# A four-layer graph network on one core: every layer as unsplit float32 in four column tiles, with rows laid out as (feature quarter, node)

### What is the reference?

```python
h = jnp.maximum(_layernorm(x, axis=-1), 0.0)
# layer 0: attention over the graph, 16 heads of 64
q = h @ wq.T + bq;  k = h @ wk.T + bk;  v = h @ wv.T + bv
q2 = (q @ wiq.T + biq).reshape(N, H, D).transpose(1, 0, 2)   # k2, v2 likewise
scores = jnp.einsum('hnd,hmd->hnm', q2, k2) * scale + mask[None]
out = jnp.einsum('hnm,hmd->hnd', jax.nn.softmax(scores, axis=-1), v2)
x = x + out.transpose(1, 0, 2).reshape(N, OUT_F) @ wo.T + bo
# layer 1: h @ W1s.T + bias, W1s scattered from 1536 edge weights (96 x 96 corner)
# layer 2: A2 @ (h @ W.T + b), A2 the normalised adjacency
# layer 3: A3 @ (relu(A3 @ (h @ W1) + b1) @ W2) + b2, 1024 -> 256 -> 1024
```

### Which lines change?

All layers multiply unsplit float32 in four column tiles; the split copies of weights and activations are gone, and the ring of chunks has twelve places. The order of the weights becomes q, k, iq, ik, v, iv, o, W, so the scores are made during v. From v on, a layer's weights stay resident and are gone through once for each group of 32 nodes (`group_pass`). Rows of x are (feature quarter, node of the group) on 128 partitions; norm statistics of the quarters are joined by a small matmul (`spread_stats`). The residual and the later biases are summed in PSUM by matmuls. The norms between o, W and W1 run by node group, between pieces of other groups' passes. `keep_busy` is gone between layers.

```diff
-TILED = LAYERS[:5]
-RAW_RING = 6
-SPLIT_RING = 5
-KEEP_BUSY = (8, 8, 8)
+SEQ = ["q", "k", "iq", "ik", "v", "iv", "o", "W"]
+RING = 12
+MB = MID // Q
...
+            def row_tile(acc, z, g, kt, w, width, start, stop):
+
+                for qr in range(Q):
+                    last = mm(acc[32 * qr:32 * qr + 32, :], z[:, kt, 32 * g:32 * g + 32],
+                              w[:, width * qr:width * (qr + 1)], start, stop)
+                return last
...
+            def group_pass(name, g, z, kts, acc, done, fresh=False, z_ready=None):
+
+                for kt in kts:
+                    p = place(name, kt // TPC)
+                    if g == 0 and kt % TPC == 0:
+                        wait_raw(pe, p)
+                    if z_ready:
+                        z_ready(kt)
+                    last = row_tile(acc, z, g, kt, weight_tile(p, kt % TPC), FB, fresh and kt == 0, kt == KT - 1)
...
+            def values(g):
+
+                for pair in range(2):
+                    for qr in range(Q):
+                        for odd in range(2):
+                            r = 2 * pair + odd
+                            last = mm(ps[DH * odd:DH * odd + DH, 4 + qr, pair * N:(pair + 1) * N],
+                                      v2[32 * qr:32 * qr + 32, g, DH * r:DH * r + DH],
+                                      probs_t[32 * qr:32 * qr + 32, r, g, :], g == 0 and pair == 0, g == G - 1)
...
+            def aggregate(layer, g):
+
+                pe.wait_ge(ev(f"as{layer}"), g + 1)
+                for j in range(2):
+                    for qr in range(Q):
+                        last = mm(ps[:, 4 + qr, j * N:(j + 1) * N], u[32 * qr:32 * qr + 32, g, j * P:(j + 1) * P],
+                                  a_s[32 * qr:32 * qr + 32, g, :], g == 0 and j == 0, g == G - 1)
...
+            group_pass("o", 0, h_t, range(KT), x_ps(0), "o_mm", z_ready=z_after_attention)
+            group_pass("o", 1, h_t, range(0, 3), x_ps(1), "o_mm")
+            spread_stats(1, 0)
+            group_pass("o", 1, h_t, range(3, 8), x_ps(1), "o_mm")
+            first_bias(0)
+            u1_turn(0)
+            group_pass("o", 2, h_t, range(0, 2), x_ps(2), "o_mm")
+            graph_layer(0)
...
+            group_pass("W", 0, q_t, range(KT), x_ps(0), "W_mm", z_ready=z_after_second)
+            for g in (1, 2):
+                group_pass("W", g, q_t, range(0, 3), x_ps(g), "W_mm")
+                spread_stats(3, g - 1)
+                group_pass("W", g, q_t, range(3, 8), x_ps(g), "W_mm")
+                third_bias(g - 1)
+                aggregate(3, g - 1)
...
             for kt in range(KT):
...
+                z_after(3, kt)
+                for g in range(G):
+                    last = row_tile(ps[:, 3, MB * g:MB * (g + 1)], k_t, g, kt,
+                                    raw[:, P_W1 % RING, kt * MID:(kt + 1) * MID], MB, False, kt == KT - 1)
```

More of the change, by code:

```diff
@@ L213, in _ @@
         def _(sp_):
[L214 to L235, removed]
@@ L305, in _ @@
             last.then_inc(ev("mask"), 1)
[L307 to L329, removed]
         @block.scalar
         def _(act):
+            for qr in range(2, Q):
+                act.dma_start(x_q[32 * qr:32 * qr + 32], x_quarter(x, qr)).then_inc(ev("x_in"), 16)
             act.wait_ge(ev("eps"), 1)
@@ L340, in _ @@
             act.dma_start(bt[:], bias_t).then_inc(ev("bt_in"), 16)
[L341 to L353, removed]
@@ L402, in _ @@
+            act.wait_ge(ev("rstd0"), 1)
+            act.wait_ge(chunk_used, place("q", CPL))
+            evacuate_scaled("q", range(G))
+            act.wait_ge(chunk_used, place("k", CPL))
+            evacuate_scaled("k", range(G))
             act.wait_ge(ev("deg"), 2)
             act.activation(dsq[:], deg[:], ACT.Sqrt).then_inc(ev("dsq"), 1)
-            leading("v", z_t, 4, ready=2)
+            act.wait_ge(chunk_used, place("iq", CPL))
+            act.wait_ge(ev("tr_q"), 2)
             evacuate("iq")
-            split(20)
@@ new lines, in _ @@
+            exponentials(0)
+            exponentials(1)
+            act.wait_ge(ev("v_mm"), 2)
+            act.wait_ge(ev("tr_iq"), 2)
+            evacuate_scaled("v", (0, 1))
+            exponentials(2)
+            act.wait_ge(chunk_used, place("v", CPL))
+            evacuate_scaled("v", (2,))
+            exponentials(3)
+            for r in range(4):
+                act.wait_ge(ev("probs_tr"), r + 1)
+                act.activation(probs_t[:, r], ps[:, 4 + r, 0:G * N].rearrange("p (g n) -> p g n", g=G),
+                               ACT.Copy).then_inc(ev("probs_t"), 1)
@@ new lines, in _, with aggregated @@
+            u1_across(2)
+            root(2, 2)
+            def aggregated(layer, dst):
+                for qr in (1, 3):
+                    act.wait_ge(ev(f"agg{layer}_mm"), qr + 1)
+                    act.activation(dst[:, 2 * qr:2 * qr + 2, :], ps[:, 4 + qr, 0:2 * N].rearrange("p (j n) -> p j n", j=2),
+                                   ACT.Copy).then_inc(ev(f"agg{layer}_act"), 1)
+            aggregated(2, q_t)
+            for g in range(G):
+                root(3, g)
+            aggregated(3, k_t)
@@ new lines, in normalise @@
+            def normalise(r):
+                dve.wait_ge(ev("exps"), r + 1)
+                link(dve.reciprocal(rs[:, Q * r:Q * r + Q], sm[:, Q * r:Q * r + Q]))
+                dve.tensor_tensor(probs[:, r], probs[:, r],
+                                  rs[:, Q * r:Q * r + Q].unsqueeze(1).unsqueeze(3).broadcast_to((N, G, Q, 32)),
+                                  ALU.mult).then_inc(ev("normalized"), 1)
+            for r in range(4):
+                row_maximum(r)
+            normalise(0)
@@ new lines, in _ @@
+            summarise(1, 0, "o_mm")
+            centre_part(0)
+            scale_part(0)
+            summarise(1, 1, "o_mm")
+            summarise(2, 0, "x2_mm")
+            centre_part(1)
+            scale_part(1)
+            centre(2, 0)
+            scale(2, 0)
+            summarise(1, 2, "o_mm")
+            summarise(2, 1, "x2_mm")
+            centre_part(2)
+            scale_part(2)
+            centre(2, 1)
+            scale(2, 1)
+            summarise(2, 2, "x2_mm")
+            centre(2, 2)
@@ new lines, in _ @@
+            scale(2, 2)
+            aggregated(2, q_t)
+            for g in range(G):
+                summarise(3, g, "W_mm")
+                centre(3, g)
+                scale(3, g)
+            aggregated(3, k_t)
+            dve.wait_ge(ev("ag_mm"), 1)
+            dve.tensor_copy(ag_t[:, 1, :], ps[:, 5, 0:N]).then_inc(ev("ag_second"), 1)
+            for g in (0, 2):
+                dve.wait_ge(ev("W2_mm"), g + 1)
+                dve.tensor_copy(result[:, g, :], x_ps(g)).then_inc(ev(f"result{g}"), 1)
@@ new lines, in chunk @@
+            def chunk(name, j, z):
+                p = place(name, j)
+                wait_raw(pe, p)
+                for t in range(TPC):
+                    kt = TPC * j + t
+                    if name == "q" and j == 0:
+                        pe.wait_ge(ev("h_t_odd" if t else "h_t_even"), 1)
+                    for g in range(G):
+                        last = row_tile(group_ps(name, g), z, g, kt, weight_tile(p, t), FB, kt == 0 and g != 1, kt == KT - 1)
+                last.then_inc(chunk_used, 1)
@@ L801, in transposes @@
+            def transposes(name, banks, groups=range(G), per_bank=1):
+                src = y_t[y_buf[name]]
                 for j in range(2):
-                    for g in range(G):
-                        pe.wait_ge(ev(f"y_{name}"), 1 + g // 2)
-                        last = pe.transpose(ps[:, banks[j], g * P:(g + 1) * P], y_t[:, g, j * P:(j + 1) * P], ident[:])
+                    for g in groups:
+                        pe.wait_ge(ev(f"y_{name}"), 1 + g // per_bank)
+                        last = pe.transpose(ps[:, banks[j], g * P:(g + 1) * P], src[:, g, j * P:(j + 1) * P], ident[:])
@@ L889, in _ @@
-            transposes("ik", (6, 7))
-            chunk("iv", 20, "v", (1,))
-            pe.wait_ge(ev("iq_t"), 2)
-            pe.wait_ge(ev("ik_t"), 2)
-            for pair in range(2):
-                for k in range(4):
-                    for odd in range(2):
-                        kt = 4 * pair + k
-                        r = slice(DH * odd, DH * odd + DH)
-                        last = mm(ps[0:N, 4 + 2 * pair + odd, k * N:(k + 1) * N], q2t[r, kt, :], k2t[r, kt, :], True, True)
-                        if k == 3:
-                            last.then_inc(ev("scores"), 1)
@@ L982, in _ @@
-            last.then_inc(ev("hid_mm"), 1)
-            for k in range(2):
-                pe.wait_ge(ev("hid"), k + 1)
-                mm(ps[:, 4 + k, 0:N], hid[:, k * P:(k + 1) * P], a3t[:], True, True).then_inc(ev("ag_mm"), 1)
-            last_chunks([C_W2], 0, "ag", [(part_ps(i), a, b) for i, (_, a, b) in enumerate(PARTS)], ev("W2_part"),
-                        first=True, z_ready=ev("ag_l"))
+            chunk("ik", 0, k_t)
```

(111 more changed lines are left out.)

796 lines of the change are left out of this document (328 added, 468 removed).

### What did one profiled run look like?

One profiled execution on the slowest core, in us unless ns is written; L12 is line 12 of the kernel. 1 busy time (PEld: TensorE's weight loads), 2 busy tenths in 40 slices (PEclk: granted clock), 3 DMA queues, 4 the chain that ended last, 5 costly groups with the idle time before them and its releaser, 6 DMA issues.

```text
span 141.7 us, 3459 instructions
## 1 busy us (share of the span) xinstructions
PE 128.4 (91%) x1489; PEld 92.6 (65%) x1489; DVE 81.2 (57%) x156; ACT 55.3 (39%) x98; POOL 37.4 (26%) x61
## 2 busy tenths in 40 slices
PE   3999999999999999999999986599996799997881
PEld 4975655658565656556676655488875788886860
DVE  1679602002300170029499999998479999787831
ACT  4265010002000620264499996599533255002210
POOL 4078994000200008200000458006456000032000
PEclk9999999999999999999999999559999879999999
DMA  5999999999999999998999999999700000000003
GB/s 136 386 388 412 419 423 412 428 405 430 409 358 384 412 375 333 395 414 305 333 383 373 369 336 356 342 362 309 291 12 0 0 5 0 0 0 0 0 0 111
DMA packets 6276, 38.28 MB, mean 270 GB/s; under 512 B 1235, under 2 KB 1332, under 8 KB 1910
## 3 DMA queue, kind: packets, MB, share of 16 engines
q1 hardware_dynamic: 5568, 37.92, 70.0%
q10 hardware_dynamic: 694, 0.16, 0.6%
HBM read 37.68 MB, written 0.39 MB: 269 GB/s over the span
## 4 chain that ended last, share of the span: by engine, by line
PE 71%; DVE 16%; ACT 6%; DMA 3%; issue 2%; DVEq 0%
PE ps L749 37%; PE ps L732 31%; DVE w_lo L478 4%; ACT arena L421 4%; DVE u L698 3%; DMA xa<-x 3%; PE ps L804 2%; DVE stats L510 2%; ACT w_hi L352 2%; DVE mv L514 1%; DVE arena L488 1%; DVE arena L644 0%; DVE nmx L620 0%; DVE arena L616 0%; DVE a_s L697 0%
## 5 line engine op out<-in xcount | busy, mean ns | idle before, releaser
L478 DVE TENSOR_TENSOR w_lo<-raw,w_hi 128x2048 fp32r<-128x2048 f32 (+1 forms) x17 | 34.2, 2036 | 0.4 <-ACT w_hi L352 0.4
L749 PE MATMUL ps<-raw,h_t 128*32 128x256 f32 x576 | 32.1, 380 | 0.0
L352 ACT ACTIVATE w_hi<-raw 128x2048 fp32r<-128x2048 f32 (+1 forms) x16 | 26.8, 1690 | 4.8 <-DMA raw<-weights 3.0
L749 PEld LDWEIGHTS ps<-raw,h_t 128*32 128x32 f32 x576 | 18.2, 110 | 12.4 <-issue 0.8
L362 ACT ACTIVATE y_t<-ps 128x512 f32<-128x512 f32 x5 | 3.0, 598 | 41.0 <-PE ps L749 41.0
L732 PE MATMUL ps<-w_hi,set_a_hi 128*96 128x512 f32 (+1 forms) x46 | 14.8, 367 | 0.5 <-DVE set_a_lo L506 0.5
L732 PE MATMUL ps<-w_lo,set_a_hi 128*96 128x512 f32 (+1 forms) x46 | 14.3, 355 | 0.0
L732 PE MATMUL ps<-w_hi,set_a_lo 128*96 128x512 f32 (+1 forms) x46 | 14.2, 351 | 0.0
L732 PE MATMUL ps<-ident 128*128 128x128 f32 x72 | 10.9, 317 | 2.3 <-POOL digit L252 2.1
L732 PEld LDWEIGHTS ps<-ident 128*128 128x128 f32 x72 | 10.3, 229 | 2.8 <-POOL digit L252 2.1
L732 PE MATMUL ps<-w_hi,set_b_hi 128*96 128x256 f32 (+1 forms) x32 | 9.6, 346 | 2.6 <-DVE set_b_lo L498 2.6
(11 more groups left out here) (142 smaller groups left out, 167.8 us busy)
## 6 DMA issues: line engine op xcount, KB each, us to landing
raw<-weights SPq DMA_DIRECT2D x34, 1024.0 KB, 9.2
arena<-bias_rows SPq DMA_DIRECT2D x2, 384.0 KB, 8.8
xa<-x SPq DMA_DIRECT2D x1, 384.0 KB, 3.7
u<-bias_rows SPq DMA_DIRECT2D x1, 384.0 KB, 8.6
y_sb<-bias_rows SPq DMA_DIRECT2D x1, 384.0 KB, 14.1
out<-xa SPq DMA_DIRECT2D x1, 288.0 KB, 2.6
out<-xa ACTq DMA_DIRECT2D x1, 96.0 KB, 2.1
bt<-bias_t ACTq DMA_DIRECT2D x1, 24.0 KB, 12.4
```

The costliest lines, as they stand in the source:

```text
L352: act.activation(w_hi[:, i % SPLIT_RING, s], raw[:, raw_slot(c), s], ACT.Copy)\
L478: dve.tensor_tensor(w_lo[:, i % SPLIT_RING, s], raw[:, raw_slot(c), s], w_hi[:, i % SPLIT_RING, s].bitcast(f32), ALU.subtract)\
L749: last = pe.matmul(acc[32 * q:32 * q + 32, :], z_of[z][:, kt, 32 * g:32 * g + 32], w[:, t, FB * q:FB * (q + 1)], start=kt == 0 and g != 1, ...
```

### What were the times without the change?

| What | Value |
|---|---|
| median of 3 runs | 143.08 us |
| profiled execution, and its span | 143.64 us, 141.7 us |
| PE (TensorE matmul) busy | 128.4 us, 91% |
| DVE (VectorE), ACT (ScalarE) busy | 81.2 us (57%), 55.3 us (39%) |
| chain that ended last | PE 71%, DVE 16%, ACT 6%, DMA 3%, issue 2% |
| DMA | 38.28 MB, mean 270 GB/s over the span |

### What happened to the run time?

The edit cost 4.6% of the run time.

The changed kernel took 150.22 us (median of 4 runs, 148.66 to 150.82) beside 143.65 us for the kernel before in the same comparison: a ratio of 1.046, with a 95% interval of 1.033 to 1.059. It is slower. The forecast was 134 us. The profiled execution took 149.62 us, its span is 147.5 us.

The account below looks back on a forecast made before the run. TensorE was taken to bound the kernel up to about 70 us, its stream broken behind that by softmax and norms; o at about 87 us plus later terms ended the span near 135.5 us, less overlap 134 us, range 127 to 141.

Parts of the forecast that it names:

- hides two of three groups' norms: Norms around o and W: the change hides two groups' norms; only the last group's norm, graph layer and second norm remain serial.
- priced o at 12 us and W at 13 us: Layers o and W: o takes 12 us with the small matmuls between its pieces, W takes 13 us.
- left 6.5 us for the last group: Between o and W: the last group's norm, graph layer and second norm stay serial, about 6.5 us.
- 2.5 us to the copy and the store: End of the kernel: the copy and store take 2.5 us, ending the span near 135.5 us.
- may fall again: Serial stretch after o: without fillers the clock may fall again; no size was given.
- priced every small record at 53 ns: Small matmuls: about 53 ns per record however few its columns; attention values about 5 us, W1 6 to 10 us.
- the way to a slower kernel that the forecast named: W1 at 10 us, values at 6 us, o, W and W1 entered at half clock: 145 us; slower by over 2%, 0.08.
- not at 87: Ahead of o: v or iv, scores, transposes and values bring o to about 87 us, 3 earlier.
- An unsplit layer takes 10.5 us: Layer matmuls: an unsplit layer takes 10.50 us and a split one no less, 72 matmuls taking 11.5 us at full clock.
- the softmax is hidden: Softmax, where VectorE spends 11.5 us on weight splits: the change removes the splits and hides it behind v and iv.
- last norm: Between W and W1: the last norm takes 3 us, where W to W1 had 3.7 us.
- W2 and its steps: Behind W1: W2 with its steps takes 4.5 us.

### Why was the prediction wrong?

**The main cause of the measured outcome.** The changed kernel is slower, 150.2 us against 143.7 where 134 us had been forecast, mainly because of the row layout (feature quarter, node). A row of x now lies on four partitions, so every norm joins four sets of statistics: a multiplication on VectorE (0.18 us), a small matmul on TensorE (0.40 us) and a read of PSUM, for each of three groups. With these joins alone left out the kernel took 144.68 us, level with the kernel before (ratio 1.004 against 1.046). The joins cost 4.5 us between the two profiled executions and 6 us by the ratios, most of the loss of 5.8 and 6.6 us. In that run o took 13.0 instead of 14.6 us, the stretch from o to W 8.8 instead of 9.8 us, W 14.3 instead of 15.2 us and the stretch from W to W1 2.9 instead of 4.3 us. The store, which the same layout cuts up, cost another 2 us; gains elsewhere, as the earlier start of o (1.25 us), paid for a part of both.

**The step that failed** was "hides two of three groups' norms". The forecast put the norms of two groups between pieces of other groups' passes, priced o at 12 us and W at 13 us with them (10.5 us of passes each), and left 6.5 us for the last group. But TensorE was the bound there, and each hidden norm is made of small matmuls on that same engine. O took 14.6 us where its 192 records take 10.5 us, so the pieces and their interruptions cost 4.1 us and not 1.5 (2.5 us with the joins left out). W took 15.2 us, but there 2.2 us are the half clock, and without them the forecast's 13 us hold. What was left serial was no shorter than before, either: 9.8 us from o to W's first pass, against 9.2 before and 6.5 in the forecast; 0.9 us of it went with the joins, and from 108 us on it ran at half clock. The kernel before had already hidden most of its norm, by column parts of the layer: only its last 256 columns had an addition and statistics behind o. Interleaving itself is likely right: with o's three passes back to back the kernel took 153.4 us (ratio 1.063 against 1.046, the intervals overlapping a little), and W began 3.0 us later. It wins back part of what the layout costs.

**The end was priced too low.** The forecast gave 2.5 us to the copy and the store. They took 5.7 us: the output was written with the quarter as the outer dimension, 4, and the DMA share stayed at 0.26. With the store cut into quarters of 32 rows the share rose to 0.52, the stretch behind the last copy fell from 5.3 to 3.35 us, and the kernel took 148.86 us, ratio 1.027 instead of 1.046, the intervals overlapping a little. Why the share did not rise further was not tried. The Trainium skill (DMA: Bandwidth & Descriptors, section "Why a DMA increments its semaphore by 16 and not by 1") says that a transfer uses the largest number of DMA engines, up to 16, that divides the slowest dimension of both sides; the trace agrees, 4 of 16 being 0.25.

**The clock** was named, "may fall again", but had no term in the sum. It was at half from 108 to 118 us and again in W1. Its price in W is 2.2 us, an estimate from two traces: the first 88 records took 7.25 us, and 5.0 us at full clock. That is all by which W exceeds its forecast. The clock does not explain the loss against the kernel before, which had half clock as well, from 90 to 95 us and from 112 to 115 us: with full-array matmuls as fillers in the waits of both, which gave o, W and W1 full clock, the changed kernel took 148.3 us, with its store cut into quarters too, and the kernel before 140.5 us.

**Two terms were too high.** The forecast priced every small record at 53 ns, from 64 records that kept TensorE busy for 3.4 us, and carried that over to other shapes. The products of attention and values (96 records) took 1.6 us instead of 5, and W1 (192 records) 4.0 us instead of 6 to 10. So the way to a slower kernel that the forecast named, 145 us with these two dearer still and o, W and W1 entered at half clock, is not what happened either: only the half clock in W and W1 came. O nevertheless began at 89.0 us and not at 87: the matmuls that put the residual into PSUM (1.8 us), the matmuls that copy the adjacency onto the quarters (1.2 us) and the joined statistics of the first norm (0.85 us) were not in the sum.

**What was right.** An unsplit layer takes 10.5 us, no more than a split one at full clock (11.4 us for o in the kernel before with full-array fillers ahead of it). The splits went off ScalarE and VectorE, and TensorE was busy 16.00 of 16.00 us from 68 to 84 us, so the softmax is hidden. But ahead of o that was worth only 1.25 us; the work that came with the layout, 3.9 us in the three items above, filled much of what the splits had left.

Against the forecast's 135.5 us for the span (from which it took 1.5 us off for overlap to say 134), the terms differ by +2.0 (start of o), +2.6 (o), +3.3 (o to W), +2.2 (W), +1.3 (last norm), -3.0 (W1), +0.4 (W2 and its steps) and +3.2 us (store): together 12 us, the distance to 147.5.

### What carries over to other kernels?

Work that is "hidden" between matmuls is only hidden from other engines; count it on TensorE if TensorE is the bound, matmul by matmul, and compare what stays serial with what the old kernel had already hidden. A layout that spreads a row over partitions makes every norm a trip through TensorE, so price one such trip and multiply. Before a rewrite, look for the granted clock in the stage: in the old kernel, full-array fillers ahead of o, between o and W and between W and W1, and two GpSimd additions moved out of the way, gave 139.3 us, where the rewrite gave 150.2.

### What did the runs show of the hardware?

- The clock fell without an idle TensorE. Behind a stretch of small matmuls, with TensorE busy 1.97 and then 2.00 of 2.00 us, the granted clock went from 1.00 to 0.56 (from 2.4 towards 1.2 GHz) at 106.3 us. Identity matmuls put into the waits behind that left it at half until 119.7 us; with 128 x 128 by 256 matmuls of weights in these waits and two earlier ones it fell at 108.3 us and was back by 112 us. The Trainium skill (TensorE: Matmul & The Clock Gate, section "HAM oscillation — how this bites in real kernels") puts such losses down to idle gaps between bursts; here the clock fell without such a gap, and the measurement decides.
- Behind 187 records of 64 columns in 2.84 us TensorE stood 1.31 us with no wait in the profile; with 1.7 us of long matmuls in the middle of such a run it did not (one run). The cause is open.
- VectorE's operation on 96 x 512 took 2.01 us beside an addition on GpSimd and 0.48 us alone. The Trainium skill (SBUF — State Buffer, section "SBUF: two separate sides") says that the ports which some of VectorE's operations share with GpSimd are an exclusive lock, held for a whole instruction; the trace agrees: the operation ended at 108.53 us, 0.3 us behind the addition, which ended at 108.24.
